# An eight-core audio tower with quantisation on the fly: first job in halves, ternary sums in PSUM, late places for slabs

## The diff under test

- Job 0 is loaded in two DMAs of half the columns; its maximum and its magnitudes are taken by halves. ScalarE and VectorE no longer wait for the first constants at the start; ScalarE executes one tiny function there. The identity's narrow copy goes after the embedding, and the identity is loaded first among the constants.
- A ternary job's last step on VectorE, the sum of `more` and `w`, is left to TensorE: each 128x128 block is the sum of two matmuls with the identity in float32 PSUM, in place of one bf16 transpose. A job is turned in four parts of 512 columns, not two of 1024, all through one bank.
- The magnitudes are folded 16 times rather than 4, so that VectorE reduces 128x128 and not 128x512; the mean and its half come of one two-operation instruction each.
- Ahead of L3 six places (buffers of the last ternary jobs) are added to the five of the ring.
- The ORDER lists are new: for VectorE the first runs are 0, 4, 11, 15 where they were 0, 2, 10, 9.

```diff
-RING = 5
+RING, LATE_PLACES = 5, 6
+FOLDS = 16
...
             def start_load(self, e):
...
+                if self.half_in:
+                    e.dma_start(self.w[:, 0:HALF], self.load[:, 0:HALF]).then_inc(self.half_in[0], 16)
+                    e.dma_start(self.w[:, HALF:], self.load[:, HALF:]).then_inc(self.in_sem, 16)
+                    return
...
             def dve(self, e):
+                amax, base, rbase = (self.job.stat[:, i, :] for i in range(3))
+                at = 0
+                if self.job.half_in:
+                    at = HALF
+                    e.wait_ge(*self.job.half_in)
+                    e.tensor_reduce(amax[:, 0:at // GROUP], by_group(self.job.w[:, 0:at]), AX, ALU.max, apply_absolute_value=True
+                                    ).then_inc(in_order.sem, 1)
...
-                e.tensor_reduce(amax, by_group(self.job.w), AX, ALU.max, apply_absolute_value=True).then_inc(in_order.sem, 1)
+                e.tensor_reduce(amax[:, at // GROUP:], by_group(self.job.w[:, at:]), AX, ALU.max, apply_absolute_value=True
+                                ).then_inc(in_order.sem, 1)
...
         class TurnWeights(Step):
...
-                for i in range(self.width // P):
-                    c = self.part * self.width + i * P
-                    t = e.transpose(self.view[:, i * P:(i + 1) * P], self.src[:, c:c + P], self.idn[:, :])
+                w, more = (x[:, self.cols] for x in (self.job.set.w, self.job.set.more))
+                for c in range(0, JOBW // 4, P):
+                    e.matmul(self.bank.ap[:, c:c + P], w[:, c:c + P], ident16[:, :], start=True, stop=False)
+                    t = e.matmul(self.bank.ap[:, c:c + P], more[:, c:c + P], ident16[:, :], start=False, stop=True)
                 t.then_inc(q_turned.sem, 1)
 
             def late_act(self, e):
-                cols = slice(self.part * self.width, (self.part + 1) * self.width)
                 e.wait_ge(*self.turned)
-                e.copy(self.dst[:, cols], self.view[:, 0:self.width]).then_inc(q_copied.sem, 1)
+                e.copy(self.job.set.sign[:, self.cols], self.bank.ap[:, :]).then_inc(q_copied.sem, 1)
...
-                mag = self.job.set.mag.rearrange("p (b q n) -> p b q n", b=4, q=4)
-                for q in range(4):
-                    i = e.matmul(self.bank.ap[:, :].rearrange("p (b n) -> p b n", b=4), ident16[:, :], mag[:, :, q, :],
-                                 start=(q == 0), stop=(q == 3))
+                mag = self.job.set.mag.rearrange("p (b q n) -> p b q n", b=4, q=FOLDS)
+                for q in range(FOLDS):
+                    i = e.matmul(self.bank.ap[:, 0:JOBW // FOLDS].rearrange("p (b n) -> p b n", b=4), ident16[:, :], mag[:, :, q, :],
+                                 start=(q == 0), stop=(q == FOLDS - 1))
...
-                e.tensor_reduce(total.rearrange("p (b g) -> p b g", b=4), self.bank.ap[:, :].rearrange(
+                e.tensor_reduce(total.rearrange("p (b g) -> p b g", b=4), self.bank.ap[:, 0:JOBW // FOLDS].rearrange(
                     "p (b j g) -> p b g j", b=4, g=JG // 4), AX, ALU.add).then_inc(in_order.sem, 1)
                 e.wait_ge(*in_order.mark())
-                e.tensor_scalar(scale, total, 1.0 / GROUP, None, ALU.mult).then_inc(in_order.sem, 1)
-                e.wait_ge(*in_order.mark())
-                e.tensor_scalar(scale, scale, 1e-8, None, ALU.max).then_inc(in_order.sem, 1)
-                e.wait_ge(*in_order.mark())
-
-                e.tensor_scalar(half, scale, 0.5, None, ALU.mult).then_inc(t_meant.sem, 1)
+
+                e.tensor_scalar(scale, total, 1.0 / GROUP, 1e-8, ALU.mult, ALU.max)
+                e.tensor_scalar(half, total, 0.5 / GROUP, 0.5e-8, ALU.mult, ALU.max).then_inc(t_meant.sem, 1)
...
-                elif self.part == 1:
+                else:
                     step(e.tensor_tensor(s.more.bitcast(U16), s.more.bitcast(U16), s.sign.bitcast(U16), ALU.bitwise_or))
-                    step(e.tensor_tensor(s.more, s.more, s.w, ALU.subtract))
-                else:
-                    e.tensor_tensor(s.mag, s.more, s.w, ALU.add).then_inc(q_done.sem, 1)
+                    e.tensor_tensor(s.more, s.more, s.w, ALU.subtract).then_inc(q_done.sem, 1)
...
             def act(self, e):
                 jobs[0].start_load(e)
-                self.pe(e)
+                e.wait_ge(*self.ready)
+                e.activation(small[:, 0:1], small[:, 0:1], ACT.Abs)
...
-                    elif 4 <= at < 7:
-                        quant.append(Third(jobs[INT5_JOBS + j], at - 4))
-                    elif 7 <= at < 9:
-                        job = jobs[INT5_JOBS + j]
-                        late.append(TurnWeights(job, at - 7, 2, job.set.mag, job.set.sign, BF16, ident16))
+                    elif 4 <= at < 6:
+                        quant.append(Half(jobs[INT5_JOBS + j], at - 4))
+                    elif 6 <= at < 8:
+                        first = TurnWeights(jobs[INT5_JOBS + j], 2 * (at - 6))
+                        first.late()
+                        late.append(TurnWeights(jobs[INT5_JOBS + j], 2 * (at - 6) + 1))
...
+        def more_places():
+
+
+            late = []
+            by_set = [sets.buffers.index(job.set) for job in jobs[-4:]]
+            for job, at in zip(jobs[-4:], by_set):
+                late += [(ap[:, :], job.slab.read) for ap in ([], w_err[0:2], w_err[2:4], [w_err[4], w_ratio[1]])[at]]
...
```

More of the change, by code:

```diff
@@ L221, in build @@
         first_in = signal("first_in")
+        first_half_in = signal("first_half_in")
+        act_ready = signal("act_ready")
         consts_in = signal("consts_in")
-        slab_in = [signal(f"slab_in{i}") for i in range(RING)]
+        slab_in = [signal(f"slab_in{i}") for i in range(RING + LATE_PLACES)]
         nat_in = [signal(f"nat_in{i}") for i in range(3)]
@@ L292, in build @@
         slab_list, other_loads = [], []
+        slab_places = Ring([Buffer(s[:, :]) for s in slabs])
+        for place, sem in zip(slab_places.buffers, slab_in):
+            place.sem = sem
         class Slab:
             def __init__(self, src, after=None):
-                n = len(slab_list)
-                self.src, self.after = src, after
-                whole = slabs[n % RING][:, :]
+                place = slab_places.next()
+                self.src, self.after = src, list(after or ())
+                self.before, place.pending = place.pending, self
+                if not self.before and place.free:
+                    self.after.append(place.free)
+                whole = place.ap
                 self.ap = (whole if src.dtype == F32 else whole.bitcast(src.dtype))[:, 0:src.shape[1]]
-                self.arrived = slab_in[n % RING].mark(16)
+                self.arrived = place.sem.mark(16)
                 self.read = None
@@ L1271, in __init__ @@
                 assert n < len(nat_bufs) or self.load_free
-                self.in_sem = nat_in[at].sem
+                self.in_sem, self.half_in = nat_in[at].sem, None
                 self.arrived = nat_in[at].mark(16)
@@ L1280, in __init__ @@
                     self.store = stores[matrix].rearrange("p (c n) -> p c n", n=D)[:, :, j * P:(j + 1) * P]
+                if n == 0:
+                    self.half_in = first_half_in.mark(16)
                 self.slab_at = (0, 2, 5)[n] if n < 3 else None
@@ L1326, in dve @@
             def dve(self, e):
+                amax, base, rbase = (self.job.stat[:, i, :] for i in range(3))
[5 more added lines that the diff above has]
+                                    ).then_inc(in_order.sem, 1)
+                    in_order.mark()
                 e.wait_ge(*self.job.arrived)
-                amax, base, rbase = (self.job.stat[:, i, :] for i in range(3))
-                e.tensor_reduce(amax, by_group(self.job.w), AX, ALU.max, apply_absolute_value=True).then_inc(in_order.sem, 1)
+                e.tensor_reduce(amax[:, at // GROUP:], by_group(self.job.w[:, at:]), AX, ALU.max, apply_absolute_value=True
+                                ).then_inc(in_order.sem, 1)
                 e.wait_ge(*in_order.mark())
@@ L1347, in act @@
             def act(self, e):
-                e.wait_ge(*self.job.arrived)
+                at = 0
                 if self.free:
                     e.wait_ge(*self.free)
-                e.activation(self.job.v, self.job.w, ACT.Abs).then_inc(q_abs.sem, 1)
+                if self.job.half_in:
+                    at = HALF
+                    e.wait_ge(*self.job.half_in)
+                    e.activation(self.job.v[:, 0:at], self.job.w[:, 0:at], ACT.Abs)
+                e.wait_ge(*self.job.arrived)
+                e.activation(self.job.v[:, at:], self.job.w[:, at:], ACT.Abs).then_inc(q_abs.sem, 1)
         class Scaled(Step):
@@ L1560, in build, with __init__ @@
             planned = False
-            def __init__(self, job, part, parts, src, dst, dt, idn):
```

(66 more changed lines are left out.)

## What the kernel has to compute

```python
# nine stages on h (rows of 512): tokens, L0a attention, L0f attention + mixture of experts,
# L1 attention, L1 MLP, L2 attention, L2 MLP, L3 attention, L3 MLP

def mse_quant_dequant(w):            # both weights of the L1 MLP, blocks of 64
    base = jnp.maximum(amax, 1e-08) / QMAX            # QMAX = 15
    for s in np.linspace(0.4, 1.0, 16):
        scale = base * s
        deq = jnp.clip(jnp.round(wb / scale), -QMAX, QMAX) * scale
        err = jnp.sum((deq - wb) ** 2, axis=-1, keepdims=True)
        ...                                           # the scale of least error is kept

def ternary_quant(w_fp32, g=64):     # both weights of the L2 MLP, in bf16
    w = w_fp32.astype(jnp.bfloat16)
    w_g = w.reshape(-1, g)
    scale = jnp.clip(jnp.mean(jnp.abs(w_g), axis=-1, keepdims=True), 1e-08, None)
    q = jnp.clip(jnp.round(w_g / scale), -1, 1)
    w_hat = (q * scale).reshape(w.shape)
    return w + jax.lax.stop_gradient(w_hat - w)
```

## The kernel as it stood

| | us |
|---|---|
| median of 3 runs | 849.43 (848.07 to 851.4) |
| the profiled execution | 848.84 |
| its span, slowest of 8 cores | 847.0 (the cores: 843.1 to 847.0) |
| DVE busy | 693.5 (82%) |
| PE busy | 664.9 (78%) |
| ACT busy | 619.0 (73%) |
| chain that ended last | DVE 42%, PE 32%, ACT 16%, issue 8%, DMA 1% |

### Profiler output for the unedited kernel

One profiled execution on the slowest core, in us unless ns is written; L12 is line 12 of the kernel. 1 busy time (PEld: TensorE's weight loads), 2 busy tenths in 40 slices (PEclk: granted clock), 3 DMA queues, 4 the chain that ended last, 5 costly groups with the idle time before them and its releaser, 6 DMA issues.

```text
span 847.0 us, 8479 instructions; the slowest of 8 cores (843.1 to 847.0 us)
## 1 busy us (share of the span) xinstructions
PE 664.9 (78%) x2947; PEld 310.0 (37%) x2947; DVE 693.5 (82%) x925; ACT 619.0 (73%) x614; POOL 18.8 (2%) x37
## 2 busy tenths in 40 slices
PE   2997657898867666998999998866897596967678
PEld 0333214433312223433444443334344462534333
DVE  4599999889999899999879778987899889963332
ACT  2899999999878989989989999966476335300100
POOL 5300000000000000000000000000000000000000
PEclk9999999999988998999999999985898657998599
DMA  6941000442501130153446454256789512655054
GB/s 213 318 150 62 0 1 1 130 162 84 179 42 58 34 100 0 38 171 99 140 160 184 143 163 164 75 198 199 199 253 278 194 53 74 150 174 152 6 173 151
DMA packets 41322, 108.53 MB, mean 128 GB/s; under 512 B 12048, under 2 KB 21056, under 8 KB 35520
## 3 DMA queue, kind: packets, MB, share of 16 engines
q1 hardware_dynamic: 16560, 77.58, 29.4%
q10 hardware_dynamic: 24720, 30.41, 11.6%
HBM read 96.28 MB, written 11.70 MB: 127 GB/s over the span
## 4 chain that ended last, share of the span: by engine, by line
DVE 42%; PE 32%; ACT 16%; issue 8%; DMA 1%; SPq 0%; ACTq 0%; DVEq 0%
DVE errs L1471 13%; ACT w_err L1452 9%; PE bank L1059 5%; PE half L1427 4%; PE half L1434 4%; PE bank L536 4%; ACT w_int L1399 4%; PE bank L1185 4%; PE bank L911 3%; PE half L1059 2%; DVE compact L740 2%; PE half L1424 1%; DVE w_nat L1519 1%; DVE w_int L1514 1%; PE bank L843 1%
## 5 line engine op out<-in xcount | busy, mean ns | idle before, releaser
L1471 DVE TENSOR_REDUCE errs<-w_err 128x32 f32<-128x2048 f32 x128 | 287.9, 2279 | 44.5 <-ACT w_err L1452 44.0
L1452 ACT ACTIVATE w_err<-half 128x1024 f32<-128x1024 f32 x256 | 254.7, 1071 | 22.4 <-PE half L1434 15.8
L1399 ACT ACTIVATE w_int<-w_ratio 128x2048 uint8<-128x2048 f32 x128 | 250.9, 1961 | 1.0 <-DVE w_ratio L1363 1.0
L1427 PE MATMUL half<-w_int,w_err 128*128 128x512 fp8e4 x480 | 149.2, 394 | 64.1 <-ACT w_err L1452 63.9
L1434 PE MATMUL half<-w_int,w_err 128*128 128x512 fp8e4 x512 | 157.0, 389 | 0.0
L1427 PEld LDWEIGHTS half<-w_int,w_err 128*128 128x128 bf16 x480 | 36.8, 99 | 159.7 <-ACT w_err L1452 132.2
L1434 PEld LDWEIGHTS half<-w_int,w_err 128*128 128x128 bf16 x512 | 51.3, 100 | 69.4 <-issue 15.4
L536 PE MATMUL bank<-slab,xT 128*80 128x512 f32 (+4 forms) x152 | 64.9, 567 | 4.6 <-DVE rows L599 3.0
L1059 PE MATMUL bank<-slab,xT 128*80 128x352 f32 (+1 forms) x184 | 65.7, 495 | 1.3 <-ACT xT L494 1.0
L911 PE MATMUL bank<-slab,oT 128*80 128x512 f32 x104 | 53.0, 643 | 1.5 <-ACT oT L850 1.5
L1185 PE MATMUL bank<-slab,hidT 128*80 128x512 f32 (+1 forms) x104 | 49.0, 593 | 0.0
(11 more groups left out here) (237 smaller groups left out, 880.7 us busy)
## 6 DMA issues: line engine op xcount, KB each, us to landing
w_nat<-in_n_L_gu ACTq DMA_DIRECT2D x8, 1024.0 KB, 7.7
slab<-in_moe_d SPq DMA_DIRECT2D x8, 768.0 KB, 4.4
slab<-in_moe_g SPq DMA_DIRECT2D x8, 704.0 KB, 4.1
slab<-in_moe_u SPq DMA_DIRECT2D x8, 704.0 KB, 4.2
slab<-in_L_wo SPq DMA_DIRECT2D x5, 1024.0 KB, 6.9
slab<-in_L0a_wq SPq DMA_DIRECT2D x4, 1024.0 KB, 14.9
slab<-in_L0a_wo SPq DMA_DIRECT2D x4, 1024.0 KB, 4.7
L_pr_store<-w_nat ACTq DMA_DIRECT2D x4, 1024.0 KB, 5.4
```

The source lines that it names most:

```text
L1399: e.activation(c.r, c.job.v, ACT.Relu, bias=QMAX, scale=-1.0 / c.n).then_inc(q_placed.sem, 1)
L1427: e.matmul(bank, minus, c.before.r[:, part].bitcast(F8), start=False, stop=True, skip_group_check=True)
L1452: e.activation(c.d[:, half * HALF:(half + 1) * HALF], halves[half][:, :], ACT.Square, bias=-QMAX * c.n).then_inc(q_sq.sem, 1)
L1471: e.tensor_reduce(c.job.errs[:, c.k, :], by_group(c.d), AX, ALU.add).then_inc(q_read.sem, 1)
```

## Measured

Run time went down by 0.65%.

The changed kernel takes 843.18 us (median of 4 runs, 843.03 to 845.22), the kernel before 848.83 us beside it: the ratio is 0.9935, with a 95% interval of 0.9922 to 0.9947. It is faster by 5.65 us, where 19 were forecast. The profiled execution took 845.22 us; the span of its slowest core is 843.4 us.

A forecast was written before the change was run, and what follows sets the result against it. The prediction took ScalarE to bound the int5 stage, VectorE the ternary stage, and TensorE with the model's chain the last stretch. Its sum was 849.4 - 5 - 14 = 830 us, 8 times in 10 between 819 and 842.

The forecast's parts named there:

- The start: Ahead of the int5 stage: earlier scaling on VectorE moves the ScalarE-bound stage forward by about 7 us, 5 counted.
- the estimate of 12 for the end of the scaling: Job 0 on VectorE: half maximum about 1.1 us, small instructions about 1, scaling 2.29; ends near 12, not 19.10.
- The int5 stage: ScalarE all but full, 97.96 of 100 us in one stretch; the stage starts with its first candidate; no change in length counted.
- The ternary stage: VectorE taken as full, 19.42 of 20 us; 14 of the 22 us taken off it counted as gain.
- The relief itself: VectorE, 12 ternary jobs: add 1.22 us, about 0.45 of the reduction, about 0.2 small instruction; near 1.9 each, 22 in all.
- What came back: Ternary stage: twice the matmuls per turned block, four single-bank trips for two, each awaiting a ScalarE copy; mainly beside VectorE.
- strongest way to the other side: TensorE waits at the single bank, two more 1.5 us trips a job: 36 us against 29 removed, about 856; slower 0.06.
- The last stretch: After the ternary stage: bound by TensorE and the model's own chain, DMA 0.37 busy, VectorE under half; no gain counted.
- The late places: Last stretch: the added places bring nothing there, but keep slabs from becoming the limit.

## Looking back

### Why the prediction was right about the start and wrong about the two stages

The forecast was 830 us: 5 us from an earlier start of the int5 stage, 14 of the 22 us that VectorE was relieved of in the ternary stage, and nothing from the rest of the change. Measured were 843.18 against 848.83 us. The direction was right and the size was not: the change brought 5.65 us, not 19. **Two causes of like size made the gain small. The new static order, to which the forecast gave no term, pulls the model forward into the int5 stage, lengthens that stage by 6.6 us and so takes back all that the start gains; and in the ternary stage, where VectorE was taken for the limit and is only one link of a chain, 6.1 us arrive, not 14.**

- *The start, forecast 5 us: right in size.* The first candidate is placed 4.9 us earlier (15.0 against 19.9 us, median of the cores). With the old start put back into the changed kernel the time rose by 4.7 us, so it arrives whole. How it comes about was half right: the prediction let the scaling start early because it stands first on VectorE and because job 0 comes in halves. The old program with the new order has the first and not the second, and placed its first candidate at 15.2 us. The second half lands at 10.46 us in the changed kernel, where the whole load was in at 7.56 before; the estimate of 12 for the end of the scaling, 14.8 measured, failed by that. The forecast's working gave 7 us and was cut to 5 without a reason, so that the size came out is luck.

- *The int5 stage, forecast unchanged: the step that failed first.* The prediction treated ScalarE's full stage as one that only starts earlier. The change also rewrote the lists that deal out the model among the jobs. With the old program and the new order alone the kernel took 855.38 us, 6.7 more than before (about 2 of them behind the last copy, at a lower granted clock), and its int5 stage 548.6 us, where the old order gave 542.8 and the changed kernel has 549.4. Under both programs the new order put the same work in: VectorE is busy for 497 us of the stage and not 485, ScalarE for 520 and not 517, in a stage in which ScalarE works 95% of the time. What was added is the model's: its share rose from 102 to 115 us on VectorE and from 32 to 37 on ScalarE, and quantisation's stayed. That the order lengthens the stage is shown by that run. How much of it is this work and how much the waits between the engines is not isolated: of the 6 us, 3 are ScalarE's busy time and 3 its idle time.

- *What the order was to buy did not come.* The model stands 42 us ahead at the end of the mixture of experts and 30 us ahead at the end of the L1 MLP (616.4 against 646.0), but the L2 MLP, which waits for the last ternary job, ends only 3 us earlier (752.2 against 755.2). With the old program the new order took 7.7 us of VectorE work out of the ternary stage, and the stage was no shorter (178.5 against 177.2 us).

- *The ternary stage, forecast 14 us: mis-sized, measured 6.1.* The relief itself was counted rightly: VectorE has 22.3 us less to do in all. The step that failed was to read 19.42 busy of 20 us in one stretch as the limit of the whole stage, in which VectorE was busy for 157 of 178 us. The stage is a chain that passes between engines which each execute in order. Summed over the pieces of the chain of waits on the slowest core, VectorE's part of the stage fell from 111 to 60 us, while ScalarE's rose from 7 to 33, TensorE's from 51 to 66 and the issue gaps from 9 to 12. VectorE's idle time rose from 20.5 to 45.6 us; 15.9 of it are waits at the head of a ternary job for ScalarE's narrowing, of which the kernel before has none. With two banks they are 15.2 us, without the added matmuls 14.1, with the old program under the new order 6.1; no run changed them alone. The clock did not eat the gain: TensorE was granted 0.85 in the stage and 0.80 before (medians of the cores).

- *What a microsecond on VectorE was worth there.* Putting the sum back on VectorE (14.7 us, nothing else) lengthened the stage by 8.7 and the time by 9.2 us. Relieving VectorE alone in the old kernel, by 22 us, shortened the stage by 5.0 (TensorE was granted 0.78 there, against 0.80, so that a part may have gone to the clock). So 0.6 under the new order and 0.2 under the old, and not the 1 that a full engine would give. With the relief alone the chain lay on VectorE for 39 us of the stage, on TensorE for 85 and on ScalarE for 36.

- *What came back: named, and small.* The prediction's strongest way to the other side were two more trips a job through the single bank, 36 us. With two banks in turn the kernel was faster by 3.1 us, the stage by 3.7. With every second matmul of the turning and 12 of the 16 folds left out the kernel was faster by 4.4 us, the stage by 5.8; of the 23 us of TensorE work that this takes out, the change had added 18, so 5.8 is an upper bound. Together this fits the stage, as an estimate: 0.6 of the 22 us are 13, less 3.7 and up to 5.8 leaves 4 to 9, and the changed program's stage is 7.4 us shorter than that of the old program under the new order. TensorE executes the added matmuls in its order, between the model's. This is how the chain of waits of the changed kernel shows it in the L1 MLP (start us, us, what):

```profile
592.96 0.86 PE bank L1195 x2
593.82 0.89 PE half L1697 x16
594.72 1.73 PE bank L1195 x4
596.45 0.06 PE half L1615
596.50 0.06 PE half L1616
```

  The fold (L1697) and the turning (L1615 and L1616, 32 such pieces a job) stand in the model's path, between the matmuls of its down projection (L1195). The fold is not dearer than it was: 16 matmuls in 0.89 us where, in the old program under the new order, four of 512 columns took 0.86. The turning is, with 32 matmuls for 16. The Trainium skill's page "VectorE: DVE Perf Modes", in its section on the TRN2 errata, prices a matmul at `max(60, 6+FD)` cycles of 2.4 GHz; an estimate from it for the 16 folds is 16 x 134 cycles, 0.89 us, and the trace agrees.

- *The last stretch, forecast unchanged: right in the sum.* From the last copy to the last addition pass 102.6 us, 102.5 before, at a granted clock of 0.83 and of 0.85. The late places let the slabs come sooner (the DMA share is 0.08 after 811 us, and was 0.51), and TensorE had not been waiting for them. They were not taken out by themselves; on the cores of the two-bank run that were granted 0.85 the stretch took 101.4 us, so that a gain of about 1 us may hide behind the lower clock.

What stays open: the new program was not tried under the old order, whose lists have two places a job where the turning now needs four. So it is not shown that the two together would keep the start's 4.9 us and the whole of the new program's gain.

### What to carry to other kernels

When a change rewrites the order in which two threads of work share engines that execute in order, the order is a change of its own: cost it first, by what it draws into the stage whose engine is full, and time it alone on the old program. An engine that is busy for 88% of a stage is not its limit if its steps hand over to others. Nor does its part of the chain of waits size a relief: here 111 of 178 us lay on VectorE, which would make 14 of the 22, and with the relief alone 5 arrived, since the chain moved to other engines. Measure the relief alone first, and subtract what the work costs where it has gone. Work moved ahead of its turn gains nothing if the next stage waits for another thread that the move delays.

### What the runs showed of the hardware

With the same instructions, cores of one chip ended 8 us apart. In the run with VectorE relieved in the old order TensorE was full on every core from 812 to 836 us; cores 0 to 5 were granted a clock of 1.00 (2.4 GHz), cores 6 and 7 of 0.81. Ahead of it TensorE had also been full from 806 to 812 on cores 4 and 6, at a mean of 0.82 on the one and 0.55 on the other, nearer to the low level (1.2 GHz). In the run with the sum put back on VectorE all four cores of that die, 4 to 7, were granted 0.77 to 0.81 from 816 to 840 us, with TensorE full, and cores 0 and 3 of the other die 1.00. The Trainium skill's page "TensorE: Matmul & The Clock Gate", Part 1, tells of a peak-current limiter that "takes the whole die to K/N = 13/16", 0.8125. The value agrees. The extent agrees in the second of these runs and not in the first, where cores 4 and 5 of the same die stood at 1.00, and the measurement decides.

The last stretch of this kernel goes with that clock. In the run with VectorE relieved it took 103.4 us on core 0, at a mean granted clock of 0.82, and 111.9 us on core 6, at 0.74.

The first half of job 0 did not come in half the time: as medians of the eight cores the halves landed at 8.1 and 10.5 us, and the whole in one DMA at 8.2 before. The cores differ here by 1 to 2 us.
